# Attention and expert layer: four key tiles and two expert weights turned beside the scores, values copied without bias by ScalarE

### Which function is being tuned?

```python
x = x + attention(layernorm(x))        # q = (x Wq + bq) * 8**-0.5, k = x Wk, v = x Wv + bv
                                       # out = softmax(mask(q k^T)) v Wo + bo
x = x + experts(layernorm(x))          # gates = top 2 of softmax(x gate_w^T)
                                       # y = gelu(x w1_e^T + b1_e) w2_e^T + b2_e, summed by gate
```

### Which lines change?

Only the first 12 key tiles and 7 groups of weights are turned and copied in the setup. Key tiles 12 to 15 become side jobs of steps 35, 37, 44 and 46 (units 5 and 6), two more groups of weights become side jobs of units 9 and 10; VectorE copies the results of side jobs. The wait for the key tiles moves from ahead of the first query operand's turn to ahead of the first score, and counts 12. The values' copy out of PSUM moves from VectorE (with the bias added) to ScalarE (without it); bv times Wo is computed by one matmul at step 4 and added to the output bias. Odd key blocks are staged in memory of `w2T` rather than of `probs`.

```diff
-EARLY_W = 9
+EARLY_W = 7
+LATE_K = 12
...
 for _w in range(EARLY_W, W_GROUPS):
-    at_step(FIRST_STEP[2 * NG + 1 + (_w - EARLY_W) // 4] + 5 + (_w - EARLY_W) % 4, "expert_weights", _w)
+    _k = _w - EARLY_W
+    at_step(FIRST_STEP[2 * NG + 1] + 5 + _k if _k < 4 else FIRST_STEP[2 * NG + 2] + 1 + _k, "expert_weights", _w)
+for _t, _n in zip(range(LATE_K, NT), (FIRST_STEP[NG + 1] + 6, FIRST_STEP[NG + 1] + 8, FIRST_STEP[NG + 2] + 6, FIRST_STEP[NG + 2] + 8)):
+    at_step(_n, "k_tile", _t)
+at_step(4, "out_bias", 0)
...
             def k_highs(b):
...
                 nc.scalar.copy(rows[:, :, HI0:HI0 + HD], k_ps.rearrange("p i (h d) -> p (i h) d", d=HD)).then_inc(k_high, 1)
+                if b == 0:
+                    act.wait_ge(zeros_ready, 1)
+                nc.scalar.copy(v_op[:, TB * b:TB * b + TB, 0:H * VC].rearrange("p i (h c) -> p i h c", c=VC)[:, :, :, 0:HD],
+                               v_ps.rearrange("p i (h d) -> p i h d", d=HD)).then_inc(v_copied, 1)
...
-            k_operand(8, 12)
-            weights(6, 7)
-            k_operand(12, 16)
-            weights(7, EARLY_W)
+            k_operand(8, LATE_K)
+            weights(6, EARLY_W)
...
-            def qv_block(b):
+            def q_block(b):
...
-                                               op0=ALU.mult, op1=ALU.add)
-                nc.vector.tensor_tensor(
-                    v_op[:, tiles, 0:H * VC].rearrange("p i (h c) -> p i h c", c=VC)[:, :, :, 0:HD],
-                    v_ps.rearrange("p i (h d) -> p i h d", d=HD),
-                    bias_sb[:, 1, :].rearrange("p (o h d) -> p o h d", o=1, d=HD).to_broadcast([P, TB, H, HD]),
-                    ALU.add).then_inc(qv_copied, 1)
+                                               op0=ALU.mult, op1=ALU.add).then_inc(q_copied, 1)
...
+                if what == "k_tile":
+                    nc.vector.tensor_copy(k_op[:, :, P * a:P * a + P], misc_bf).then_inc(misc_read, 1)
+                if what == "out_bias":
+                    nc.vector.tensor_tensor(bias_sb[:, 2, :], bias_sb[:, 2, :], misc[:, 0:D], ALU.add).then_inc(misc_read, 1)
...
                 if b >= 1:
-                    pe.wait_ge(qv_copied, b)
+                    pe.wait_ge(q_copied, b)
+                    pe.wait_ge(v_copied, b)
                     pe.wait_ge(k_left, b)
...
-            k_turn(8, 12)
-            weights(6, 7)
-            k_turn(12, 16)
-            weights(7, EARLY_W)
+            k_turn(8, LATE_K)
+            weights(6, EARLY_W)
+
+            def k_tile(t):
+                for c in range(H // 2):
+                    ins = turn(misc_bf[:, c, :],
+                               kst[t // TB % 2][:, t % TB, 2 * c:2 * c + 2, :].rearrange("p h r -> p (h r)"), identb[:])
+                return ins
...
+                if what == "k_tile":
+                    pe.wait_ge(k_split, a // TB + 1)
+                    k_tile(a).then_inc(misc_filled, 1)
+                if what == "out_bias":
+                    pe.wait_ge(bv_spread, 1)
+                    pe.wait_ge(wo_in, 16)
+                    nc.tensor.matmul(misc[:, 0:D], bv_wide[:], wo_sb[:], start=True, stop=True).then_inc(misc_filled, 1)
...
-            pe.wait_ge(kop_ready, NT)
-
             pe.wait_ge(flag_ready, 1)
...
+                if n == 0:
+                    pe.wait_ge(kop_ready, LATE_K)
+                if kt >= LATE_K:
+                    pe.wait_ge(misc_read, MISC_USE["k_tile", kt])
```

More of the change, by code:

```diff
@@ L139 @@
 LAST_SIDE = max(SIDE)
-MISC_USERS = ("q_operand", "small_weights", "expert_weights", "project", "x2_turn", "logits", "gates_turn",
+MISC_USERS = ("q_operand", "k_tile", "out_bias", "small_weights", "expert_weights", "project", "x2_turn", "logits", "gates_turn",
               "b2_add", "y_turn")
@@ L238, in build_layer @@
         early = probs[:].rearrange("p a g n -> p (a g n)")
-        kst = early[:, 0:TB * H * ROWS].bitcast(BF16).rearrange("p (b i h r) -> p b i h r", b=2, i=TB, h=H)
         sq = early[:, 4096:6144].rearrange("p (b c i n) -> p b c i n", b=2, c=2, i=TB)
@@ L261, in build_layer @@
         w2T = sb("w2T", [P, E, FT, D], F32)
+        kst = [a.bitcast(BF16).rearrange("p (i h r) -> p i h r", i=TB, h=H)
+               for a in (early[:, 0:TB * H * ROWS // 2], w2T[:, E // 2:E].rearrange("p e f d -> p (e f d)"))]
+        bv_col = sb("bv_col", [P, 1], F32)
+        bv_wide = sb("bv_wide", [P, P], F32)
         raws = sb("raws", [E * FT, 2, D], F32)
@@ L288, in build_layer @@
         xn_ready, xn_turned, xnT_copied = sem("xn_ready"), sem("xn_turned"), sem("xnT_copied")
-        qkv_done, qv_copied = sem("qkv_done"), sem("qv_copied")
+        qkv_done, q_copied, v_copied = sem("qkv_done"), sem("q_copied"), sem("v_copied")
+        bv_spread, max_late_turned, max_late_read = sem("bv_spread"), sem("max_late_turned"), sem("max_late_read")
         k_high, k_left, k_split, k_turned, kop_ready = (
@@ L321, in _ @@
                 sp.dma_start(wqkv[:, c, :], w).then_inc(wqkv_in, 16)
-            for c, b in enumerate((bq, bv, bo)):
+            for c, b in ((0, bq), (2, bo)):
                 sp.dma_start(bias_sb[:, c, :], b.rearrange("(a d) -> a d", a=1).to_broadcast([P, D])).then_inc(bias_in, 16)
+            sp.dma_start(bv_col[:], bv.rearrange("(d a) -> d a", a=1)).then_inc(bias_in, 16)
             for w in range(STAGED):
@@ L387, in _ @@
             nc.gpsimd.memset(heads[:, :, H, :], 0.0).then_inc(zeros_ready, 1)
-            k_rows = kst[:].rearrange("p b i h r -> p (b i h) r")
-            nc.gpsimd.memset(k_rows[:, :, GUARD:GUARD + 3], GUARD_WEIGHT)
-            nc.gpsimd.memset(k_rows[:, :, GUARD + 3:ROWS], 0.0).then_inc(zeros_ready, 1)
+            for half in kst:
+                k_rows = half.rearrange("p i h r -> p (i h) r")
+                nc.gpsimd.memset(k_rows[:, :, GUARD:GUARD + 3], GUARD_WEIGHT)
+                ins = nc.gpsimd.memset(k_rows[:, :, GUARD + 3:ROWS], 0.0)
+            ins.then_inc(zeros_ready, 1)
             step(nc.gpsimd.memset(identb[:], 0.0))
@@ L400, in _ @@
                     pool.wait_ge(summed, b - 1)
-                pool.wait_ge(qv_copied, b + 1)
+                pool.wait_ge(q_copied, b + 1)
                 q_b = q_sb[:, TB * b:TB * b + TB, :]
                 nc.gpsimd.tensor_tensor(sq[:, b % 2, 0], q_b, q_b, ALU.mult).then_inc(q_squared, 1)
+            pool.wait_ge(bias_in, 48)
+            nc.gpsimd.tensor_copy(bv_wide[:], bv_col[:].to_broadcast([P, P])).then_inc(bv_spread, 1)
             pool.wait_ge(norms_ready, 1)
@@ L415, in _ @@
             pool.wait_ge(xn_ready, NB)
-            pool.wait_ge(bias_in, 48)
+            pool.wait_ge(misc_read, MISC_USE["out_bias", 0])
             for b in range(NB):
@@ L448, in k_highs @@
                     act.wait_ge(k_turned, TB * (b - 1))
-                rows = kst[:, b % 2].rearrange("p i h r -> p (i h) r")
+                rows = kst[b % 2].rearrange("p i h r -> p (i h) r")
                 nc.scalar.activation(sq[:, b % 2, 1], k_ps, ACT.Square)
                 nc.scalar.copy(rows[:, :, HI0:HI0 + HD], k_ps.rearrange("p i (h d) -> p (i h) d", d=HD)).then_inc(k_high, 1)
+                if b == 0:
+                    act.wait_ge(zeros_ready, 1)
+                nc.scalar.copy(v_op[:, TB * b:TB * b + TB, 0:H * VC].rearrange("p i (h c) -> p i h c", c=VC)[:, :, :, 0:HD],
+                               v_ps.rearrange("p i (h d) -> p i h d", d=HD)).then_inc(v_copied, 1)
             def k_operand(first, last):
@@ L666, in _ @@
             dve.wait_ge(zeros_ready, 2)
-            qv_block(0)
+            q_block(0)
             split_k(0)
             norm_block(2)
-            qv_block(1)
+            q_block(1)
             split_k(1)
@@ L673, in _ @@
             head_norms(0)
-            qv_block(2)
+            q_block(2)
             split_k(2)
@@ L677, in _ @@
             q_high(0)
-            qv_block(3)
+            q_block(3)
             dve.wait_ge(zeros_ready, 3)
@@ L702, in _ @@
             with dve.If(too_wide > 0):
-                dve.wait_ge(k_turned, NT)
+                for t in range(LATE_K, NT):
+                    dve.wait_ge(max_late_turned, t - LATE_K + 1)
+                    nc.vector.tensor_copy(k_op[:, :, P * t:P * t + P], misc_bf).then_inc(max_late_read, 1)
+                dve.wait_ge(k_turned, LATE_K)
                 dve.wait_ge(keys_ready, 1)
@@ L762, in side @@
                 if what == "expert_weights":
-                    nc.vector.tensor_copy(w2T[:, a - E].rearrange("p f d -> p (f d)"), misc[:]).then_inc(misc_read, 1)
+                    to = w1T[:, a] if a < E else w2T[:, a - E].rearrange("p f d -> p (f d)")
+                    nc.vector.tensor_copy(to, misc[:]).then_inc(misc_read, 1)
+                if what == "k_tile":
+                    nc.vector.tensor_copy(k_op[:, :, P * a:P * a + P], misc_bf).then_inc(misc_read, 1)
+                if what == "out_bias":
```

(8 more changed lines are left out.)

### What does the profiler show before the change?

How to read it: one execution, slowest core, us unless ns; L and a number is a source line. 1 busy time by engine, 2 the same in 40 slices (tenths; PEclk the granted TensorE clock), 3 DMA queues, 4 the chain that set the end, 5 groups by cost and what they waited for, 6 DMA issues and landing times.

```text
span 544.4 us, 8942 instructions
## 1 busy us (share of the span) xinstructions
PE 488.4 (90%) x3410; PEld 253.7 (47%) x3410; DVE 318.7 (59%) x702; ACT 447.4 (82%) x554; POOL 55.1 (10%) x56
## 2 busy tenths in 40 slices
PE   1966879789999998989999999999999899999995
PEld 1865222222313232221213212467788788888884
DVE  6796583775635555323423032389976776666665
ACT  1468779789898898999999999985788778787873
POOL 4110000210000006000003200491000000000000
PEclk9997799999999999999999999998999999999999
DMA  6501011000000100000000300011112111111210
GB/s 191 174 20 61 2 20 20 7 8 10 10 11 11 58 12 1 13 10 3 8 4 8 61 6 7 0 30 39 45 54 59 39 52 44 63 57 41 68 48 19
DMA packets 17740, 18.98 MB, mean 35 GB/s; under 512 B 2256, under 2 KB 11392, under 8 KB 17568
## 3 DMA queue, kind: packets, MB, share of 16 engines
q1 hardware_dynamic: 17696, 18.39, 12.3%
HBM read 15.17 MB, written 1.11 MB: 30 GB/s over the span
## 4 chain that ended last, share of the span: by engine, by line
PE 43%; ACT 22%; issue 9%; DVE 6%; POOL 3%; SPq 1%; DMA 0%; ACTq 0%; DVEq 0%
ACT probs L507 19%; PE pv L1108 14%; PE ring L1091 13%; PE pv L1070 8%; PE ring L1053 4%; POOL w_parts L435 2%; DVE probs L866 2%; PE misc L897 2%; ACT h_sb L519 1%; POOL w_parts L433 1%; ACT h_hi L524 1%; SPq L357 1%; PE misc L1008 1%; PE misc L987 1%; PE misc L997 1%
## 5 line engine op out<-in xcount | busy, mean ns | idle before, releaser
L507 ACT ACTIVATE probs<-ring 128x1024 f32<-128x1024 f32 (+10 forms) x316 | 270.3, 1011 | 24.9 <-PE ring L1053 24.3
L1070 PE MATMUL pv<-probs,v_op 128*32 128x512 f32 (+11 forms) x1376 | 160.2, 538 | 9.5 <-DVE probs L866 9.1
L1053 PE MATMUL ring<-q_op,k_op 64*128 64x512 bf16 (+11 forms) x688 | 107.3, 350 | 14.6 <-ACT probs L507 7.1
L519 ACT ACTIVATE h_sb<-ring,b1T 128x512 f32<-128x512 f32 x128 | 80.9, 684 | 36.1 <-PE ring L1091 30.7
L891 DVE TENSOR_TENSOR h_lo<-h_sb,h_hi 128x1024 fp32r<-128x1024 f32 x64 | 80.0, 1257 | 38.5 <-ACT h_hi L524 38.5
L866 DVE TENSOR_TENSOR probs<-probs,mask 128x400 f32<-128x400 f32 (+11 forms) x76 | 48.2, 659 | 86.5 <-ACT probs L507 86.2
L1053 PEld LDWEIGHTS ring<-q_op,k_op 64*128 64x128 bf16 x688 | 27.2, 93 | 144.5 <-ACT probs L507 122.6
L1091 PE MATMUL ring<-x_parts,w_parts 128*128 128x512 f32 x384 | 92.6, 390 | 0.0
L1108 PE MATMUL pv<-h_hi,w_parts 128*128 128x512 f32 x248 | 84.9, 404 | 4.6 <-issue 3.1
L1091 PEld LDWEIGHTS ring<-x_parts,w_parts 128*128 128x128 f32 x384 | 71.9, 188 | 15.9 <-issue 1.0
L524 ACT CAST h_hi<-h_sb 128x1024 fp32r<-128x1024 f32 x64 | 67.2, 1050 | 2.0
(11 more groups left out here) (128 smaller groups left out, 332.9 us busy)
## 6 DMA issues: line engine op xcount, KB each, us to landing
gb<-gates_dram SPq DMA_DIRECT2D x32, 256.0 KB, 3.1
raw<-in_L_ffn_w_dram SPq DMA_DIRECT2D x16, 256.0 KB, 2.9
sums<-o_sb SPq DMA_DIRECT2D x128, 16.0 KB
x_sb<-_attn_hidden_states_dram SPq DMA_DIRECT2D x4, 256.0 KB, 4.2
limrow<-limit_dram SPq DMA_DIRECT2D x1, 1024.0 KB, 9.7
out_dram<-x_sb SPq DMA_DIRECT2D x4, 256.0 KB, 2.4
wqkv<-in_L_attn_Wq_dram SPq DMA_DIRECT2D x1, 64.0 KB, 3.7
wqkv<-in_L_attn_Wk_dram SPq DMA_DIRECT2D x1, 64.0 KB, 3.4
```

What stands on the lines that cost most here:

```text
L507: nc.scalar.activation(to, of, ACT.Exp).then_inc(ring_drained, 1)
L519: ins = nc.scalar.activation(h_sb[:, m % 2, f, :], ring[:, s % 3, k, :], ACT.Gelu_apprx_tanh, bias=b1T[:, FT * (m % E) + f:FT * (m % E) + ...
L1053: ins = nc.tensor.matmul(to, k_op[rows, 2 * g + c, P * kt:P * kt + P], q_op[rows, u % 2, c, c0:QB], start=True, stop=True, tile_position=( ...
L1070: ins = nc.tensor.matmul(pv[32 * k:32 * k + 32, c0:QB], v_op[:, kt, col:col + 32], probs[:, n % 3, k, c0:QB], start=(kt == 0), stop=(kt == ...
```

### How fast was the old version?

| what | value |
|---|---|
| three runs | 543.75, 543.99, 544.14 us |
| profiled execution | 546.19 us, span 544.4 us |
| busy share of the span | PE 90%, ACT 82%, DVE 59%, POOL 10% |
| 20 to 40 us (setup) | DVE busy 19.22 of 20.00 us, ACT 12.72, PE 14.90 |
| 40 to 50 us (setup) | DVE busy 9.01 of 10.00 us, ACT 9.24, PE 8.21, granted clock 0.66 |
| 50 to 60 us | DVE busy 3.54 us, ACT 6.94, PE 5.59, granted clock 0.76 |
| 100 to 120 us (scores) | PE busy 17.52 of 20.00 us, ACT 17.02 |
| 150 to 200 us (scores) | PE busy 47.03 of 50.00 us, ACT 46.32 |

### Did it help?

Change in run time: +0.46%.

The changed kernel took 547.31 us (median of 4 runs, 546.76 to 547.68) against 544.04 us before: a ratio of 1.0046, with a 95% interval of 1.0028 to 1.0063. In a second measurement, on another chip, it took 547.41 against 545.05 us, a ratio of 1.0038 (1.0020 to 1.0057). So it is slower: the medians are 3.3 and 2.4 us apart, the ratios put it at 2.5 and 2.1 us, where 1.2 us faster was forecast.

What follows compares the result with a forecast made beforehand. VectorE's chain was to decide the setup, with ScalarE and TensorE nearly full in the scores. Gain 3.2 us less loss 2.3 gave 0.9 faster, put at 1.2 for mask waits: 542.8 us, range 540.8 to 545.2.

Steps and rivals of the forecast that it cites:

- The start's gain: Setup: the first query operand's copy on ScalarE starts at 48.9 us instead of 52.14, a gain of 3.2 us.
- VectorE's chain: Setup: VectorE decides and loses four additions, two counted, 1.3 us, so its query operand ends at 48.1 instead of 49.44.
- The turn that follows the query operand at once: End of setup: flag read while VectorE still works, then 0.8 us for the turn, so the copy starts at 48.9.
- The additions left in the third block turn into a wait: Third setup block: VectorE's addition ended at 31.60, ScalarE's high key parts came at 31.57, so removing it brings a wait.
- The scores' loss: Scores: late key tiles 2.0 us, weight groups 0.2, bias matmul and its addition about 0.1; together 2.3 us.
- The four key tiles: Scores, late steps of units where TensorE sets the pace: eight turns per tile, 0.5 us each, 2.0 us in all.
- two groups of 0.66 us: Scores, full steps: two weight groups against ScalarE's 0.18 us wait per group, 0.4 us less slack, counted as 0.2.
- The bias matmul: Scores: the matmul and its addition take about 0.1 us.
- The strongest way to the other side: Start gains only 1 us, key turns and VectorE copies cost 3.2: 546.4 us; slower by over 0.2% given 0.18.

### Why was the prediction wrong?

**The main cause.** Before the scores, TensorE reads a flag and branches over a fallback that these inputs never enter. The change put the turns of four key tiles into that fallback too and took others out ahead of it, and so moved both branch and target in TensorE's program. The branch then lasted 3.35 us (3.63 in a second trace) instead of 0.37, with a 16 KB packet of TensorE's instruction queue moving inside it, and the first query operand, ready at 48.35 us, was turned at 50.77. With nothing taken away but the turns of these four tiles and their copies in the fallback, which never run here, the branch took 0.37 us, the scores began at 50.6 instead of 53.6 us, and the kernel took 545.5 us, 1.0007 of the kernel before (0.9997 to 1.0018), where the changed kernel has 1.0038 to 1.0046. With 64 waiting instructions put at the start of TensorE's program and nothing removed, the branch was 0.37 us again and the span 543.7 instead of 546.0 us. The length of the jump isn't the cause: it was as long there, and in a kernel with the late turns but the values' copy and bias left on VectorE, where the branch took 0.46 us. In those two kernels a packet of the instruction queue moved between 30 us and the branch (at 35.0 and 43.1 us); in the changed kernel none moved from 22.0 us until 0.95 us after the branch had begun. Where exactly the edges of the fetched pieces lie in the program, and what sets when the next one is fetched, no run shows.

**How much of the time it is.** Counted from ScalarE's reading of the first projection, the changed kernel began the scores after 37.7 and 38.0 us in its two traces, and after 35.1 with the turns in the fallback left out and 35.0 with the waiting instructions: the slow branch costs 2.6 to 3.0 us there. In device time the medians fell by 1.9 and 1.4 us. The executions don't all fit: three of ten of the changed kernel took 545.1 to 545.6 us at a mean granted clock of 0.982, the same as the executions of the two kernels with a fast branch at that clock (544.8 to 545.6), and the other seven took 547.1 to 548.7. No trace shows the branch in the three quick ones, so whether it was fast there stays open. Nor is the branch the whole loss: with the late turns alone and a fast branch the kernel was still 0.9 us slower than before at the median.

**The start's gain, forecast at 3.2 us: this step failed.** The forecast had TensorE read the flag and branch while VectorE still worked, so that the turn could follow the query operand at once. The flag was read in time (46.5 to 47.4 us), but the branch outlasted VectorE by 2.4 us. The forecast put the branch at nothing; it took 3.35 us. Measured against the second trace of the kernel before (first exponential at 53.09 us), the changed kernel began the scores 0.5 us later in its first trace and 1.0 us later in its second (54.11). Without the slow branch they began 2.5 us earlier with the turns in the fallback left out and 1.3 us earlier with the waiting instructions. So even the gain that would be there without the branch was over-sized by 0.7 to 1.9 us.

**VectorE's chain, forecast to end at 48.1 us by losing two additions: 48.35 measured, by luck.** Counted from the reading of the first projection, VectorE's last query copy ended after 31.0 us before and after 32.5 in the changed kernel: the chain grew by 1.5 us. It ended early only because the first projection was read at 15.89 us instead of 18.46, which the forecast didn't have. Both come from the values' move: with the late turns alone neither is there. ScalarE's value copies stand ahead of its other copies (ahead of the second projection TensorE waited 0.92 us for a weight copy instead of 0.43), the fourth projection began 0.95 us later by the same count, and it took 4.0 us instead of 2.9, at a granted clock of 0.50 in part of it; VectorE waited 2.4 to 2.8 us for it in every kernel with the values' move and 0.2 in those without. And the bias bv is loaded as 0.5 KB instead of 64 KB, the first expert weights land earlier, and the first projection is read 1.2 to 2.4 us sooner than in the second trace of before.

**The turn that follows the query operand at once: right where the branch was fast.** In the kernel before the turn began 2.05 us after VectorE's last query copy; with the late turns alone it began 0.06 us after it, with the chain unchanged (30.9 us). That is where the late turns gain: the scores began after 33.8 us instead of 35.2, counted from the first projection. With the values' move alone they began after 36.2, 1.1 later than before. Against this, the first step of the scores came 1.7 us after the operand's copy began instead of 1.5 in every kernel with late turns, where the granted clock at 50 to 60 us was 0.50 to 0.61 instead of 0.73 to 0.76.

**The additions left in the third block turn into a wait: right.** VectorE waited 0.78 us for ScalarE's high key parts there.

**The scores' loss, forecast at 2.3 us: right in sum, wrong in its parts.** From the first exponential to the last output copy the kernel before takes 298.5 us (53.09 to 351.6) and the changed one 300.7 (54.11 to 354.8), 2.2 more. The four key tiles cost 1.46 us, 0.37 each and not 0.5: the two units that hold them took 15.39 and 15.26 us between output copies, against 14.77 and 14.42. Part of a turn hides in a wait for the mask, as the forecast allowed. The unit that holds two more groups of weights took 0.26 us more, where 0.2 was forecast; but that 0.2 didn't follow from its rows, as two groups of 0.66 us less 0.18 us of slack each would be about 1 us, so this hit is luck. The bias matmul can't be told from the rest: the first four units took 0.2 us more together, but the first of them lay between 10.7 and 12.0 us in the changed kernel and its variants; with the values' move alone, which has the bias matmul, the scores took 298.6 us, 0.1 more than before. And 0.3 stands in one late unit (28.48 instead of 28.19 us), without a cause shown.

**The strongest way to the other side, 546.4 us, named only part of the mechanism.** It had the start gain only 1 us because ScalarE's copies delay the fourth block, and the key turns cost 3.2 (with its other terms that makes about 546.5). The delay in the fourth block came; the key turns cost 1.46, and the branch did the rest.

**The sum of what was measured.** 1.0 us later at the first exponential, 2.2 more in the scores, 1.1 less in the expert steps make 2.1 us, which is the 2.1 us between the spans of the second traces (546.0 and 543.9) and the ratio of 1.0038. The 1.0 us at the start is 1.8 us gained by the earlier first projection, 1.6 lost in VectorE's chain, 1.1 lost from its end to the operand's copy (the branch) and 0.2 to the first step. The 1.1 us in the expert steps (191.2 us from last output copy to the end instead of 192.3) goes with the clock: the trace of before shows a granted clock of 0.93 and 0.90 from 360 to 380 us and the changed one 1.00. What decides whether the clock falls there no run shows; it stayed up with the values' move alone and with the waiting instructions, and fell with the late turns alone and with the turns in the fallback left out.

### What carries over to other kernels?

A fallback that is never entered isn't free: the branch over it can wait for its target's instructions, so read the branch's own duration in the queue's rows after every change to a body or to what stands ahead of it, above all where a critical engine stands idle with "issue" as the only reason. Work that leaves one engine's chain counts only as far as its neighbours in a tightly coupled setup don't gain a wait: VectorE lost its four additions here, and its chain grew by 1.5 us. Look at small loads too that stand ahead of a load that TensorE waits for: one of 64 KB cut to 0.5 KB let TensorE go on 1.5 us sooner.

### What did the runs show of the hardware that wasn't expected?

- The same taken branch on TensorE's queue took 0.365 to 0.371 us in four traces, 0.46 and 0.62 us in one each, and 3.35 and 3.63 us in the two of the changed kernel. With the same jump of 231 places, counted in TensorE's program, it was 3.35 us from place 516, 0.46 from 513 and 0.365 from 580. A 16 KB packet of the instruction queue moved 0.95 us after the start of the slow branch, which then ended 1.5 us later; with the turns in the fallback left out one moved 1.0 us after the branch's start too, when the branch was over.
- With one of the three bias loads cut from 64 KB to 0.5 KB, TensorE's first turn of expert weights came at 10.74 us without a wait; with all three at 64 KB it came at 12.24, after a wait of 1.26 us for the DMA, and with the late turns alone, which has all three again, at 12.42 after 1.39 us.
- TensorE had the same 2.3 us of idle time ahead of the fourth projection in the kernel before and in those with the values' move. Its granted clock fell to 0.50 (1.2 GHz) only in the latter, and the projection took 3.83 to 4.53 us instead of 2.90. What makes the difference wasn't tried.
